# First-layer projections from vocabulary tables and one-hot tokens, without the embedding block

## The chip, the cores and the metric

One core of a Trainium2 chip runs the whole program. The metric is the device time of one execution in microseconds (us): 2208.21 us, the median of three runs (2202.03 to 2213.22).

## What is computed

Eight sequences of 512 tokens pass through a two-layer encoder with banded attention and one global token, then a head with induced attention, then a mixture of experts. The change touches the first lines only:

```python
x = emb[call]                                    # call: 8 x 512 token ids, emb: 128 x 192
for l in range(L):                               # L = 2
    a = _longformer_attn(x, att_mask, Wq[l], bq[l], Wk[l], bk[l], Wv[l], bv[l], Wo[l], bo[l], W, G_IDX)
    x = _ln(x + a, g1[l], beta1[l])
    h = jax.nn.relu(x @ W1[l].T + b1[l]) @ W2[l].T + b2[l]
    x = _ln(x + h, g2[l], beta2[l])
```

Inside the attention the queries, keys and values are `(x @ Wm.T + bm)`, split into 12 heads of 16. In layer 0 a token's row of `x @ Wm.T` depends on its id alone, and there are 128 ids.

## The kernel before

`embed` is a block of its own. SP loads the embedding table and the ids (spread over all partitions, in 8 chunks), DVE casts each chunk and compares it with the partition's number (L219, L221), PE multiplies the one-hot chunk with the table (L247, 64 records of 192 columns), ACT copies the rows to `x0` to `x7` (L256). DVE also builds the key biases `kb`, which SP stores to HBM. All engines then meet (`leave`, `clear`) before the next block.

`tower` runs 16 items: item m is sequence m % 8 in layer m // 8. The work of an item is 24 pairs of heads and tiles, one pair a step, and every engine walks the same list of steps g. Around the pairs lie the pieces of the other items, at fixed offsets p = g - 24 m. The constants in `tower` hold them. For item m:

- A_XT (-19): PE turns x into `xT` (L424, 8 records), ACT copies it (L874).
- A_QK (-18 to -15): one piece of the queries or keys a step, two calls of `matmul` with 512 moving columns in plain f32 (L450, 4 records). ACT evicts it with the bias as the rounded upper part (L882), DVE then forms the lower part (L1010). SP stores it to HBM (L629) and reads it back head by head (`restack`, L653, 12 DMAs) at A_STACK (-12).
- A_V (-5, -4): the values, four calls of 192 columns each (L431, 8 records), evicted by DVE (L1028).
- A_GLOB (-2): POOL copies the global key's columns into `k_st` (L781).
- steps 0 to 23: the scores (L593), the maxima on DVE (L973, two a step), 11 steps later the turned scores (L533, L544) with the exponentials on ACT (L865), then the weighted values (L561); DVE's `gather` (L986 to L996) every 8 steps.
- XB (18), C_STAT to C_X1 (43 to 46), C_UP (47 to 52), C_DOWN (58 to 61), F_STAT to F_FINISH (63 to 66): output projection, layer norms, feed-forward. POOL does the roots of the variances (L730, L732), `xb` (L792), the residual base (L801) and the last scale and shift (L814, L817).

Counted modulo 24, the turn of the next item falls in step 5, its queries and keys in 6 to 9, its values in 19 and 20; the F and C pieces of older items fill steps 15 to 24. Steps named below without an item are such residues. The stretch of 24 steps is called a period; period n holds the pairs of item n and the A pieces of item n + 1. Each engine executes its own list strictly in order. Dense results share a ring of three PSUM banks (`dense`), scores and turned scores have two each.

`fp32r` is f32 with a rounded mantissa. A product of two rounded operands is one PE record, a plain f32 call is two. `q_st`, `k_st` and `qk` are held rounded, the upper and lower parts together giving f32 precision.

## Time and profile before

| | us |
|---|---|
| median of three runs | 2208.21 |
| lowest, highest | 2202.03, 2213.22 |
| profiled execution | 2218.15 |
| its span (first to last instruction) | 2216.3 |
| PE busy in it | 1933.5 (87%) |
| DVE busy | 1344.3 (61%) |
| ACT busy | 881.5 (40%) |
| POOL busy | 790.4 (36%) |

A busy share is the mean over the embedding, 16 items of the tower, the head and the experts. The mean granted clock of TensorE is 0.881 of full speed. The profiled execution is 9.9 us above the median of the runs.

### The profile page before, as it was taken

Reading aid. Unit: us, or ns where it says so; the run is one execution under the profiler, and the core shown is the slowest. Engines: PE = TensorE matmul, PEld = TensorE weight load, DVE = VectorE, ACT = ScalarE, POOL = GpSimd, SP = SyncE. Lnnn points to the kernel's source line nnn. Section 1 sums busy time; section 2 is a strip of 40 time slices with the busy share of each in tenths; the row PEclk is TensorE's granted clock in tenths of the full one; section 3 lists DMA queues with packets and bytes.
Section 4 is the critical chain, followed back from the end, with each engine's and each line's share of the span. In section 5 each row is a group of like instructions: output and inputs, shape, how many; then the busy total and the mean of one; then the engine's idle time right before and its main releaser. Section 6 shows DMA issues by size and latency. Waiting matters only on the chain. (4 is left out here: it accounts for less than half of the span.)

```text
span 2216.3 us, 39247 instructions
## 1 busy us (share of the span) xinstructions
PE 1933.5 (87%) x11961; PEld 1292.7 (58%) x11961; DVE 1344.3 (61%) x4492; ACT 881.5 (40%) x1964; POOL 790.4 (36%) x1118
## 2 busy tenths in 40 slices
PE   6589999999999999999988768888776289999976
PEld 4234555555655556555655446566554179999973
DVE  2345665666655666556662546867765547777757
ACT  2144444444444444444432224656454123333334
POOL 0012322333213333123330221225767735555556
PEclk7579999999999999999987766988767589999995
DMA  6423443234442344423400224532221477677653
GB/s 162 75 49 52 74 73 62 43 45 74 73 67 56 53 72 73 74 45 44 59 21 30 49 67 88 109 67 61 55 62 38 138 241 239 222 230 229 194 164 123
DMA packets 118724, 207.72 MB, mean 94 GB/s; under 512 B 25396, under 2 KB 51510, under 8 KB 117992
## 3 DMA queue, kind: packets, MB, share of 16 engines
q1 hardware_dynamic: 105000, 183.86, 37.7%
q0 software_dynamic: 10176, 17.09, 2.3%
q10 hardware_dynamic: 3344, 4.26, 0.7%
q8 instruction: 102, 1.67, 0.4%
q14 instruction: 102, 0.84, 0.1%
HBM read 147.63 MB, written 64.66 MB: 96 GB/s over the span
## 5 line engine op out<-in xcount | busy, mean ns | idle before, releaser
L973 DVE CUSTOM_DVE_ANT_0 tower_masked<-seam_sbank,tower_band 128x258 f32<-128x258 f32 (+1 forms) x768 | 346.1, 487 | 156.2 <-PE seam_sbank L593 151.4
L2322 POOL DMA_INDIRECT scratch_yt<-experts_y,experts_rows x190 | 185.8, 978 | 182.6 <-DVE experts_y L2464 151.8
L865 ACT ACTIVATE seam_probT<-seam_tbank 128x384 f32<-128x384 f32 (+1 forms) x384 | 146.9, 434 | 239.0 <-PE seam_tbank L544 236.0
L865 ACT ACTIVATE tower_probT<-seam_tbank 128x384 f32<-128x384 f32 (+1 forms) x384 | 146.1, 432 | 159.0 <-PE seam_tbank L544 158.2
L514 PE MATMUL seam_dbank<-tower_oxT,tower_w 96*128 96x512 f32 x384 | 199.0, 642 | 10.7 <-ACT tower_oxT L902 9.2
L593 PE MATMUL seam_sbank<-seam_k_st,seam_q_st 49*128 49x258 f32 (+1 forms) x768 | 165.7, 427 | 27.2 <-POOL seam_k_st L781 14.8
L757 POOL TENSOR_TENSOR tower_glob<-tower_vglob,tower_pglob 128x136 f32<-128x136 f32 x96 | 39.8, 415 | 411.3 <-DVE x L996 209.9
L2380 PE MATMUL experts_ybank<-experts_w,experts_hid 128*128 128x128 f32 x1520 | 185.1, 275 | 0.0
L2368 PE MATMUL experts_hbank<-experts_zT,experts_w 128*128 128x256 f32 x760 | 183.5, 385 | 1.6 <-ACT experts_zT L2404 1.6
L2380 PEld LDWEIGHTS experts_ybank<-experts_w,experts_hid 128*128 128x128 f32 x1520 | 177.2, 192 | 0.1
L2417 ACT ACTIVATE experts_hid<-experts_hbank,experts_w 128x256 f32<-128x256 f32 x190 | 79.8, 471 | 206.6 <-PE experts_hbank L2368 206.6
L533 PE MATMUL seam_tbank<-tower_bandT,tower_identb 128*128 128x128 bf16 (+1 forms) x768 | 130.8, 253 | 29.1 <-ACT tower_probT L865 16.8
L533 PEld LDWEIGHTS seam_tbank<-tower_bandT,tower_identb 128*128 128x128 bf16 x768 | 66.9, 99 | 147.6 <-issue 102.2
L2368 PEld LDWEIGHTS experts_hbank<-experts_zT,experts_w 128*128 128x128 f32 x760 | 139.3, 193 | 17.8 <-issue 2.3
L431 PE MATMUL seam_dbank<-tower_w,tower_hid 128*128 128x192 f32 x768 | 144.7, 339 | 0.0
L1630 POOL DMA_INDIRECT scratch_zs<-induce_z,induce_slot x128 | 127.4, 996 | 35.6 <-issue 34.8
L450 PE MATMUL seam_dbank<-seam_xT,seam_wqk 96*96 96x512 f32 x256 | 132.9, 646 | 7.6 <-ACT seam_xT L874 7.6
L431 PEld LDWEIGHTS seam_dbank<-tower_w,tower_hid 128*128 128x128 f32 x768 | 126.2, 194 | 14.9 <-issue 12.9
L593 PEld LDWEIGHTS seam_sbank<-seam_k_st,seam_q_st 49*128 49x128 f32 x768 | 74.9, 190 | 97.2 <-issue 64.9
L544 PE MATMUL seam_tbank<-seam_q_st,seam_k_st 51*128 51x256 f32 (+1 forms) x768 | 125.2, 321 | 3.8 <-DMA seam_q_st<-tower_low 3.7
L744 POOL TENSOR_TENSOR tower_pglob<-tower_negmax,tower_masked 128x4 f32<-128x4 f32 x192 | 34.5, 204 | 258.3 <-DVE tower_negmax L973 258.2
L514 PEld LDWEIGHTS seam_dbank<-tower_oxT,tower_w 96*128 96x128 f32 x384 | 68.2, 198 | 85.3 <-issue 81.5
(338 smaller groups left out, 3781.0 us busy)
## 6 DMA issues: line engine op xcount, KB each, us to landing
experts_w<-ew SPq DMA_DIRECT2D x95, 578.0 KB
scratch_qk<-seam_qk SPq DMA_DIRECT2D x64, 384.0 KB, 3.6
seam_q_st<-scratch_qk SPq DMA_DIRECT2D x96, 192.0 KB, 8.7
seam_k_st<-scratch_qk SPq DMA_DIRECT2D x96, 192.0 KB, 12.2
experts_rows<-scratch_zs SPq DMA_DIRECT2D x95, 132.0 KB
scratch_kq<-seam_qk SPq DMA_DIRECT2D x8, 1024.0 KB, 5.2
experts_res<-scratch_yt SPq DMA_DIRECT2D x8, 1024.0 KB, 6.8
seam_q_st<-scratch_kq SPq DMA_DIRECT2D x48, 128.0 KB, 4.4
```

Of the source, the lines that this page charges most:

```text
L431: mm = pe.matmul(bank[:, j * D:(j + 1) * D], lhs[:, k, t * P:t * P + P], rhs[:, k, :], start=(k == 0), stop=(k == kts - 1))
L450: mm = pe.matmul(bank[0:DP, :], wqk[layer][:, w, k, c * DP:c * DP + DP], xT[:, k, :], start=(k == 0), stop=(k == KT - 1))
L514: mm = pe.matmul(bank[:, :], w1[:, k, c * P:c * P + P], oxT[:, k, :], start=(k == 0), stop=(k == KT - 1))
L533: pe.matmul(at, identb[:, :], mask, start=True, stop=False, skip_group_check=True)
L544: mm = pe.matmul(bank[:, 0:len(bl) * P], stack(k_st[j], 2 * c + e, ROWS_T)[:, 2 + t * P:2 + t * P + P], stack(q_st[j], 2 * c + e, ROWS_T)[ ...
L593: mm = pe.matmul(bank[:, 0:width(i)], stack(q_st[j], 2 * c + e, ROWS_M)[:, i * P:i * P + P], stack(k_st[j], 2 * c + e, ROWS_M)[:, first_ke ...
L865: turned.copied(act.activation(probT[slot(u, e)][:, 0:n], bank[:, 0:n], ACT.Exp), ("t", u, e))
L973: scores.copied(dve.tensor_tensor_reduce(masked[:, group % 2, e, at:at + width(i)], bank[:, 0:width(i)], band[:, BAND_AT[i]:BAND_AT[i] + w ...
L1630: pool.indirect_dma_start(out=a["zs"], out_offset=bass.IndirectOffsetOnAxis(ap=slot[m % 2][:, t, k:k + 1], axis=0), in_=z[m % 2][:, t, k, ...
L2322: pool.indirect_dma_start(out=a["yt"], out_offset=bass.IndirectOffsetOnAxis(ap=rows[q % ZB][:, h, E:E + 1].bitcast(U32), axis=0), in_=y[q ...
L2368: mm = pe.matmul(bank[:, j * TB:j * TB + TB], w[q % WW][:, W1 + c * P:W1 + c * P + P], zT[q % 2][:, :], start=True, stop=True)
L2380: mm = pe.matmul(bank[:, h * E:h * E + E], hid[q1 % 2][:, c, h * P:h * P + P], w[q1 % WW][:, W2 + c * E:W2 + c * E + E], start=(c == 0), s ...
```

## The change

The block `embed` goes. Everything that it made is made in `tower`, whose list of steps now begins at -27 (FIRST) in place of -19:

- At the start PE multiplies the transposed embedding table with the scaled query and key weights and with the value weights (two tables, 128 ids by 384 and by 192). ACT writes the rounded upper part, DVE the rest, so each table is a pair of rounded arrays; they lie over the weights that they were made from.
- For items 0 to 7 the ids of one sequence are loaded at A_IDS (-27) and turned into a one-hot tile at A_HOT (-25, for item 0 ahead of the steps) on DVE. A query or key piece is then table times one-hot (upper and lower part, contraction over 128 ids), a value tile one-hot times table. There is no turn of x in layer 0.
- x itself is needed for the residual only: POOL fetches its rows from the embedding table in HBM with four indirect DMAs at A_X (-8), 128 rows each.
- The key biases are built by DVE ahead of its steps, stored by SP, and SP waits for that store.
- The rows of ones for `k_st` and `q_st` were DMAs of ACT's queue; now SP issues them. SP's loads of the later weights move from behind A_PAD of item 0 to behind its restack.

All other offsets stay (A_QK and C_UP are now pairs of equal tuples).

```diff
-        self.wqk = [ph.sb(f"wqk{layer}", [P, 2 * KT * D]) for layer in range(LAYERS)]
-        self.wvo0 = ph.sb("wvo0", [P, 2 * KT * D])
+        self.table_qk, wqk0 = both("wqk0", 2 * KT * D)
+        self.wqk = [wqk0, ph.sb("wqk1", [P, 2 * KT * D])]
+        self.table_vo, self.wvo0 = both("wvo0", 2 * KT * D)
...
-        self.xT = ph.sb("xT", [DP, KT, S])
+        self.hot, hot_f32 = both("hot", 2 * S)
+        self.hot_f32 = hot_f32
+        self.xT = hot_f32[0:DP, :].rearrange("p (k q) -> p k q", k=KT)
...
         TILE_ORDER = (0, 1, 3, 2)
-        A_PAD, A_XT, A_QK, A_QG, A_SG, A_NORM = -19, -19, (-18, -17, -16, -15), -13, -10, -9
+        FIRST, A_IDS, A_HOT, A_X, A_PAD, A_XT = -27, -27, -25, -8, -19, -19
+        A_QK, A_QG, A_SG, A_NORM = ((-18, -17, -16, -15), (-18, -17, -16, -15)), -13, -10, -9
...
+            pe.wait_ge(emb_in, 16)
+            pe.wait_ge(wq_scaled, 1)
+            bank = dense.claim(pe, "table_qk")
+            for w in range(2):
+                for k in range(KT):
+                    mm = pe.matmul(bank[:, w * D:(w + 1) * D], embT[:, k, :], wqk[0][:, w, k, :],
+                                   start=(k == 0), stop=(k == KT - 1))
+            dense.filled(mm, "table_qk")
+            pe.wait_ge(loads_in["proj", 0], 32)
+            bank = dense.claim(pe, "table_v")
+            for k in range(KT):
+                mm = pe.matmul(bank[:, 0:D], embT[:, k, :], wvo[0][:, 0, k, :], start=(k == 0), stop=(k == KT - 1))
+            dense.filled(mm, "table_v")
...
-                    if layer:
-                        pe.wait_ge(x_final, m - B + 1)
+                if p == A_XT and layer:
+                    pe.wait_ge(x_final, m - B + 1)
                     for k in range(KT):
                         turn(("xT", m, k), x, k)
...
+                            dense.wait_copied(pe, "table_qk")
+                            pe.wait_ge(hot_ready, m + 1)
...
+                        if layer:
+                            mm = pe.matmul(bank[0:DP, :], wqk[layer][:, w, k, c * DP:c * DP + DP], xT[:, k, :],
+                                           start=(k == 0), stop=(k == KT - 1))
+                        else:
+                            mm = pe.matmul(bank[0:DP, :], table_qk[:, k, w * D + c * DP:w * D + c * DP + DP],
+                                           hot[:, j, :], start=(k == 0), stop=(k == KT - 1))
...
-                    by_rows(("v", m, t), xT, wvo[layer][:, 0, :, :], (2 * t, 2 * t + 1), KT)
...
+                    else:
+                        if t == 0:
+                            dense.wait_copied(pe, "table_v")
+                        by_rows(("v", m, t), hot[:, j:j + 1, :].broadcast_to([P, 2, S]), table_v, (2 * t, 2 * t + 1), 2)
...
+            def load_ids(m):
+                if m >= 2:
+                    dense.take(sp, ("v", m - 2, 1))
+                sp.dma_start(hot_f32[:, m % 2, :].bitcast(I32), a["ids"][:, m * S:(m + 1) * S]).then_inc(ids_in[m % 2], 16)
+
+            sp.dma_start(embT, a["embT"]).then_inc(emb_in, 16)
+            load_queries(0)
+            load_ids(0)
+            sp.dma_start(vocab[:, :], a["iota"]).then_inc(vocab_in, 16)
...
+            load_projections(0)
             sp.dma_start(ident[:, :], a["ident"]).then_inc(ident_in, 16)
-            load_queries(0)
...
+            sp.dma_start(rows_at[:, :, :], a["rows_at"]).then_inc(rows_at_in, 16)
+            sp.dma_start(band[:], a["band"]).then_inc(consts_in, 16)
...
+            for j in range(2):
+                for par in range(2):
+                    p = 64 * par + 3 * DH
+                    sp.dma_start(q_st[j][p:p + 1, :, :].bitcast(F32).rearrange("o c (t q) -> o (c t) q", q=P),
+                                 onesr[:, None, :].broadcast_to([1, H // 2 * NT, P])).then_inc(ones_in, 16)
+            sp.wait_ge(kb_parts, 5)
+            sp.dma_start(a["kb"], kb).then_inc(kb_out, 16)
+            sp.wait_ge(kb_out, 16)
             induced = fore.sync(sp, tower_turned=[("t", PAIRS * n - 1, 1) for n in (ITEMS - 1, ITEMS)])
             for g in STEPS:
                 for m, p in items(g):
+                    if p == A_IDS and 0 < m < B:
+                        load_ids(m)
                     if p == A_PAD:
                         load_pad(m)
                         if m == 0:
                             key_bias(0)
-                            for dst, src in ((headrow, "headrow"), (band, "band")):
-                                sp.dma_start(dst[:], a[src]).then_inc(consts_in, 16)
...
+                                for par in range(2):
+                                    for row in range(64 * par + ROWS_M, 64 * par + ROWS_T):
+                                        sp.dma_start(
+                                            seam.k_st[j][row:row + 1, :].bitcast(F32).rearrange("o (n q) -> o n q", q=86),
...
                                                None, ALU.mult).then_inc(qg_ready, 1)
+                if p == A_X and layer == 0:
+                    for t in range(NT):
+                        pool.indirect_dma_start(
+                            out=xs[m][:, t, :], out_offset=None, in_=a["emb"],
...
                 if p == A_GLOB:
+                    if layer == 0:
+                        pool.wait_ge(x_in[j], 16 * NT * (m // 2 + 1))
...
+                    else:
+                        pool.wait_ge(x_in[j], 16 * NT * (m // 2 + 1))
...
+            bank = dense.take(act, "table_qk")
+            act.activation(table_qk[:, 0, :], bank[:, 0:2 * D], ACT.Copy).then_inc(table_hi, 1)
+            bank = dense.take(act, "table_v")
+            act.activation(table_v[:, 0, :], bank[:, 0:D], ACT.Copy).then_inc(table_hi, 1)
...
+                dve.wait_ge(ids_in[m % 2], 16 * (m // 2 + 1))
+                if m == 0:
+                    dve.wait_ge(vocab_in, 16)
+                ids = hot_f32[:, m % 2, :]
+                dve.tensor_copy(ids, ids.bitcast(I32)).then_inc(hot_cast, 1)
+                dve.wait_ge(hot_cast, m + 1)
+                dve.tensor_scalar(hot[:, m % 2, :], ids, vocab[:, 0:1], None, ALU.is_equal).then_inc(hot_ready, 1)
...
+            def low_table(key, table, n, made):
+                bank = dense.take(dve, key)
+                dve.wait_ge(table_hi, made)
+                dense.copied(dve.tensor_tensor(table[:, 1, :], bank[:, 0:n], table[:, 0, :].bitcast(F32), ALU.subtract),
+                             key)
+
             scale_queries(0)
+            one_hot(0)
+            low_table("table_qk", table_qk, 2 * D, 1)
+            low_table("table_v", table_v, D, 2)
+            key_biases()
```

**PE in item 1's turn and query pieces (steps 5 to 9).** Before, `xT` is the turned x, `sh_ident` the identity:

```order
L593 MATMUL seam_sbank<-seam_k_st,seam_q_st 128x258 x2
L424 MATMUL seam_dbank<-sh_ident,x 96x128 x8
L593 MATMUL seam_sbank<-seam_k_st,seam_q_st 128x386 x2
L450 MATMUL seam_dbank<-seam_xT,seam_wqk 96x512 x2
L593 MATMUL seam_sbank<-seam_k_st,seam_q_st 128x258 x2
L450 MATMUL seam_dbank<-seam_xT,seam_wqk 96x512 x2
```

Now, with `seam_wqk` the table and `seam_hot` the one-hot tile:

```order
L562 MATMUL seam_sbank<-seam_k_st,seam_q_st 128x258 x2
L562 MATMUL seam_sbank<-seam_k_st,seam_q_st 128x386 x2
L414 MATMUL seam_dbank<-seam_hot,seam_wqk 96x512 x2
L562 MATMUL seam_sbank<-seam_k_st,seam_q_st 128x258 x2
L414 MATMUL seam_dbank<-seam_hot,seam_wqk 96x512 x2
```

The turn is gone; the pieces stand in the same steps.

**SP behind item 0's restack.** Eleven loads of constants and weights (`tower_w` the feed-forward weights), then `seam_hot_f`, the place that item 1's ids are loaded to:

```order
L684 DMA tower_headrow<-headrow 12x192
L686 DMA tower_identb<-identb 128x128
L686 DMA tower_bandT<-bandT 128x256
L586 DMA tower_w<-w 96x1536
L586 DMA tower_b1c<-b1c 128x6
L586 DMA tower_w<-w 128x1152
L586 DMA tower_rows<-rows 128x384
L586 DMA seam_wqk<-wqk 96x768
L586 DMA tower_cols<-cols 96x8
L586 DMA tower_wvo<-wvo 96x768
L586 DMA tower_rows<-rows 128x960
L644 DMA seam_hot_f<-ids 128x512
```

Before, these loads stood ahead of item 0's stores (L629) and restack (L653); now they stand behind both and behind eight rows of ones, and the ids of item 1 come last.

**DVE ahead of item 0's first maxima.** `seam_hot` is item 1's one-hot tile:

```order
L1042 COPY tower_vglob<-seam_dbank 128x204
L1048 COPY tower_pgT<-seam_dbank 128x48
L1107 CAST seam_hot_f<-seam_hot_f 128x512
L1109 TENSOR_SCALAR seam_hot<-seam_hot_f,tower_vocab 128x512
L975 ISA tower_masked,tower_negmax<-seam_sbank,tower_band 128x258
```

The cast and the comparison of item 1's ids are new, and stand ahead of the first maxima.

**POOL where one item ends and the next prepares (steps 15 to 18).** Before, `tower_rstd` is the root, `x` the item's rows:

```order
L732 TENSOR_TENSOR tower_rstd<-tower_rstd,tower_half 128x4
L744 TENSOR_TENSOR tower_pglob<-tower_negmax,tower_masked 128x4 x2
L814 TENSOR_TENSOR x<-x,tower_rows 128x768
L817 TENSOR_TENSOR x<-x,tower_rows 128x768
L792 TENSOR_TENSOR tower_xb<-x,seam_rows 128x768
```

Now:

```order
L729 TENSOR_SCALAR tower_rstd<-tower_mv 128x4
L731 TENSOR_TENSOR tower_rstd<-tower_rstd,tower_half 128x4
L776 DMA x<-emb,tower_rows_at 128x192 x4
L743 TENSOR_TENSOR tower_pglob<-tower_negmax,tower_masked 128x4 x2
L822 TENSOR_TENSOR x<-x,tower_rows 128x768
L825 TENSOR_TENSOR x<-x,tower_rows 128x768
L800 TENSOR_TENSOR tower_xb<-x,seam_rows 128x768
```

The four gathers of a coming item stand between the root and the last scale and shift of an item before it.

## Rows read from the trace of the kernel before

**Rows 1.** The page: its first line, and TensorE's granted clock in 40 slices.

```profile
span 2216.3 us, 39247 instructions
...
PEclk7579999999999999999987766988767589999995
```

**Rows 2.** Windows: stretch, length, busy us of each engine, clock, DMA share, GB/s.

```profile
24.40:44.00 19.60, 10.61 (x21) 3.82 (x19) 3.41 (x6) 3.81 (x6) 0.00 (x0) 0.66 0.92 239
48.50:70.00 21.50, 7.20 (x23) 6.14 (x22) 2.97 (x7) 0.77 (x2) 0.33 (x2) 0.50 0.94 110
...
475.27:543.59 68.32, 67.09 (x424) 39.12 (x424) 42.74 (x155) 29.56 (x76) 20.04 (x38) 1.00 0.37 60
460.57:475.24 14.67, 14.07 (x99) 9.48 (x99) 12.66 (x45) 6.73 (x18) 12.19 (x11) 1.00 0.10 13
491.32:504.57 13.25, 13.25 (x74) 6.03 (x70) 6.84 (x23) 7.33 (x16) 0.77 (x3) 1.00 0.22 61
```

**Rows 3.** Timeline of PE, one period of layer 0: start, length, instruction.

```profile
463.33 1.57 PE L431 MATMUL seam_dbank<-seam_wvo,seam_xT 96*128 96x192 f32 x8
464.73 0.28 PE L533 MATMUL seam_tbank<-tower_bandT,tower_identb 128*128 128x128 bf16 x2
...
491.32 1.08 PE L424 MATMUL seam_dbank<-sh_ident,x 128*96 128x128 f32 x8
492.24 0.38 PE L533 MATMUL seam_tbank<-tower_bandT,tower_identb 128*128 128x256 bf16 x2
...
493.58 1.88 PE L450 MATMUL seam_dbank<-seam_xT,seam_wqk 96*96 96x512 f32 x4
495.30 0.38 PE L533 MATMUL seam_tbank<-tower_bandT,tower_identb 128*128 128x256 bf16 x2
```

**Rows 4.** Timeline of PE: rounded-operand products, 512 and 128 columns.

```profile
517.93 1.65 PE L460 MATMUL seam_dbank<-seam_qk,seam_qg 96*128 96x512 f32 x6
...
1268.11 0.66 PE L1321 MATMUL seam_tbank<-seam_q_st 50*128 50x128 f32 x8
```

**Rows 5.** Timeline of DVE in the first query step.

```profile
494.74 0.42 DVE L996 TENSOR_TENSOR x<-tower_glob,tower_orec 128x256 f32<-128x256 f32 x1
496.29 0.75 DVE L1010 SCALAR_TENSOR_TENSOR seam_qk<-seam_dbank,tower_cols,seam_qk 96x512 fp32r<-96x512 f32 x1 [1.12 <-ACT seam_qk L882]
```

**Rows 6.** Timeline of POOL and DVE in steps 17 to 22.

```profile
459.98 1.82 POOL L814 TENSOR_TENSOR x<-x,tower_rows 128x768 f32<-128x768 f32 x1 [3.09 <-DVE x L961]
...
466.13 1.04 POOL L732 TENSOR_TENSOR tower_rstd<-tower_rstd,tower_half 128x4 f32<-128x4 f32 x1
...
468.34 1.25 DVE L961 TENSOR_SCALAR x<-x,tower_mv,tower_rstd 128x192 f32<-128x192 f32 x4
...
471.83 1.82 DVE L996 TENSOR_TENSOR x<-tower_glob,tower_orec 128x256 f32<-128x256 f32 x1
```

**Rows 7.** The page, part 5: indirect DMAs issued by POOL in a later stage.

```profile
L1630 POOL DMA_INDIRECT scratch_zs<-induce_z,induce_slot x128 | 127.4, 996 | 35.6 <-issue 34.8
```

**Rows 8.** Timeline of the start: SP's issues, the first scores, an early query piece.

```profile
13.80 0.28 SPq L209 DMA_DIRECT2D scratch_kb<-embed_kb  x1
...
24.77 1.58 SPq L636 DMA_DIRECT2D seam_k_st<-scratch_kb  x2
...
40.53 4.22 SPq L629 DMA_DIRECT2D scratch_qk<-seam_qk  x4
...
48.46 1.25 SPq L653 DMA_DIRECT2D seam_q_st<-scratch_qk  x3
...
70.48 0.58 PE L593 MATMUL seam_sbank<-seam_k_st,seam_q_st 49*128 49x258 f32 x2 [14.78 <-POOL seam_k_st L781]
71.07 0.43 DVE L973 CUSTOM_DVE_ANT_0 tower_masked<-seam_sbank,tower_band 128x258 f32<-128x258 f32 x1 [15.12 <-PE seam_sbank L593]
...
80.63 3.70 PE L450 MATMUL seam_dbank<-seam_xT,seam_wqk 96*96 96x512 f32 x4 [0.27 <-ACT seam_xT L874]
```

**Rows 9.** DMA issues from 0 to 110 us: KB of each, us to landing.

```profile
tower_w<-w SPq DMA_DIRECT2D x2, 576.0 KB, 6.3
```

214 lines of the change are left out of this document (90 added, 124 removed).

## The prediction

> **What bounds the kernel now.** The page comes first: the profiled execution took 2218.15 us (span 2216.3), 9.9 above the median of 2208.21, and the granted clock is at full speed (9) through most of the tower, but low in the first slices [rows 1]. I make the sum as a saving against the profiled execution and take it off the median. The windows come next: in one period of layer 0 PE works 67.09 of 68.32 us at clock 1.00, DVE 42.74, ACT 29.56, POOL 20.04 [rows 2]. PE bounds a period, so what PE loses there is worth up to its full length. But the shares differ by stretch: over steps 17 to 22 DVE works 12.66 of 14.67 us and POOL 12.19, over steps 5 to 9 DVE 6.84 of 13.25 [rows 2]. The timeline of the start is read last: the first scores come at 70.48, when PE had waited 14.78 us for `k_st` [rows 8]; nothing there is bound by PE. So there are two questions: what PE sheds in the periods and how much of it DVE and POOL let through, and what the new start does to the first maxima.
>
> **PE's part in a steady period.** Removed: the turn, 0.92 us from its start to the next mask (491.32 to 492.24), four query and key pieces of 1.72 (493.58 to 495.30) and two value pieces of 1.40 (463.33 to 464.73) [rows 3]. Added: a piece is two one-record products of 512 columns. Six such took 1.65 us, so 0.275 each and 0.55 a piece; it saves 1.17, four save 4.7 [rows 4]. A value piece is four records of 192 columns. No row of before has a rounded product of 192 columns with a full set of weights. The bounds are 0.083 (eight of 128 columns in 0.66) and 0.275 (512 columns) [rows 4]; I take 0.14, by the nearer width, so 0.56 a piece and 0.84 saved, twice 1.7. In all 0.92 + 4.7 + 1.7 = 7.3 us of PE work go, and 59.8 of 67.09 stay.
>
> **How much comes through.** Over steps 5 to 9 PE would need 13.25 - 5.6 = 7.65 us. DVE needs there 6.84 plus the last eviction of 0.75 that falls behind the stretch, 7.6 [rows 2, 5]. Two engines of equal load that wait for each other every step (scores for free banks, maxima for scores, the eviction for ACT's) do not run at 7.65; in step 6 `gather` stands in DVE's list ahead of the eviction as well [rows 5]. I take 9.05, so 4.2 saved, between 5.6 (no wait) and 2.8 (half lost). Steps 17 to 22 are worse. DVE has 2.0 us of air there [rows 2], and POOL gets the gathers: an indirect DMA holds it for 0.996 us and 0.27 pass before the next (34.8 over 128), so four take 5.1 [rows 7]. They stand ahead of the last scale (L814), which had waited 3.09 for DVE; that cover hides 3.1, and 2.0 come through. The next root (L732) ended at 467.17 and the normalisation that needs it started at 468.34 [rows 6], a cover of 1.2, so the normalisation comes 0.8 later while PE wants its result 1.7 earlier. Of the value pieces' 1.7 us I keep 0.4, between 0 and 1.7. What is late next is the turn of the normalised x (C_X1), which waits for it. The ids of later items, one cast and one comparison a period on DVE (0.9, two passes over 512 columns like the ones around them), fall in step 23 where DVE has room; SP issues their load two steps earlier, behind a restack that is over by then. Saved in a steady period: 4.2 + 0.4 = 4.6. The A pieces of items 3 to 7 lie in such periods (2 to 6), so 5 x 4.6 = **23 us**.
>
> **A rule that speaks against the gathers.** DVE's product in `gather` (L996) took 1.82 us beside POOL's arithmetic [rows 6], and 0.42 in a step where POOL stood still [rows 5]. The Trainium skill (SBUF — State Buffer, section "SBUF: two separate sides") says that DVE operations with two SBUF inputs and GpSimd operations take a shared pair of ports exclusively, for the whole instruction, and that DMAs issued from POOL need it to write their descriptors. By that rule, the trace agrees for POOL arithmetic; no row of before shows DMA issues beside tower work. It gives a rival, below.
>
> **The first two periods.** The clock is at half speed to beyond 100 us [rows 1, 2]. An early piece takes 3.70 [rows 8] and becomes 1.10 (twice 0.55), four save 10.4; the turn 1.8; the values twice 1.7 = 3.4. Of these 15.6 I keep 12 in period 0, since one pair of maxima, one eviction and the waits between cost a step about 2 us whatever PE does (ends 8 and 15). In period 1 the same pieces were PE's densest work ahead of item 0's output projection; without them the clock may rise only with that, and the other f32 work of the period runs longer. I take 2 saved, between -6 and +6.
>
> **The start.** Gone: the embedding and the meeting of engines behind it. Item 0's stores went out at 40.53, the restack 7.9 later at 48.46, the first scores 22.0 after that [rows 8]. Now SP stores `kb` when DVE has built it; that was 13.80 [rows 8], and DVE has fewer one-hots but waits for the weights of the tables, so I take 14.5. Add 1.8 (estimate) for its landing and 1.9 for SP's next three issues (two of them 1.58 [rows 8]): 18.2. DVE's four evictions end by then too, as two of the three banks of `dense` first hold tables. Stores, landing and restack as before: 18.2 + 7.9 + 22.0 = 48.1, **22 us earlier**. PE's table products and ACT's two copies lie inside this. The eight rows of ones for `k_st` go from ACT's queue to SP's, behind the restack, and nothing waits for them before step 11.
>
> But the maxima do not start at 48.1. SP's loads of later weights, with the rows of ones 2607 KB (two of them 576 KB each [rows 9], the rest by their shapes), now queue behind the restack, and item 1's ids (256 KB) behind them; and DVE has item 1's one-hot ahead of the first maxima. The restack fills the DMA engines to its end (share 0.94, 110 GB/s) [rows 2]; the loads then run at the 239 GB/s of the earlier loads [rows 2]: 2863 KB or 2.93 MB, by 239 GB/s 12.3 us. Ids at 60.4, cast and comparison 0.9, first maxima at 61.3 against 71.07 [rows 8]: **10 saved** of 22. Ends: 5 (loads at half that rate) and 22 (ids not late).
>
> **Sum:** 10 + 12 + 2 + 23 = 47; 2218.15 becomes 2171.2, and the median 2208.2 - 47 = **2161 us**. Items 8 to 15, head and experts change by nothing: they are only earlier. Their cover is that no instruction of theirs changed.
>
> **Rivals.**
> 1. *The ids are not late* (the DMA engines take the loads beside the restack, which moves only 110 GB/s). For it: 110 is less than half of 239. Against: share 0.94. Then the start saves 22: 2149. Chance 0.12.
> 2. *All of PE's saving comes through*: 7.3 in place of 4.6, five times, 13.5 more: 2147. Against it DVE's 12.66 of 14.67. Chance 0.08.
> 3. *POOL and DVE lock each other out*: each gather's issue stops DVE for its length, 4.0 a period, in a stretch with 2.0 of air. Another 2 to 4 lost a period with the 0.4 gone: some 3 x 6 = 18, 2179. This is the rule's case. Chance 0.12.
> 4. *The clock is lost in the thinner stretches of layer 0*, but only there; the periods then save nothing (2 + 23 gone, period 0 keeps half): 10 + 6 = 16 saved, 2192. Chance 0.09, 0.02 of it ending within 0.5%.
> 5. *The products are not one record each* (the change does not do what it says): the start and six turns alone: 10 + 6 x 0.9 = 15, 2193. Against it every rounded product of the trace [rows 4]. Chance 0.03.
> 6. *Slower, by the clock*: with DVE as pace-maker PE idles a little in every step and the granted clock falls to 1.2 GHz, as it does between 48.5 and 70 with PE busy a third and elsewhere in the first 150 us [rows 1, 2]. Each us of PE work at half clock costs one us. The point from which this decides is 47 / 6 = 8 of the 59.8 us a period. If the 7.65 of steps 5 to 9 and the 13 of steps 17 to 22 both run cold, less 5 that waits take up, a period costs 16 more, six 94: 2255. For it: the first 150 us. Against: PE stays busy for 59.8 of 63.7 us in a period. Chance 0.05.
>
> **How the numbers follow.** My forecast has 0.51 (its own range 2146 to 2176). 0.5% is 11 us, about what a measurement of this kernel can tell. Faster: forecast and rivals 1, 2, 3, 5 and 0.07 of rival 4, 0.93; within 0.5%: 0.02; slower: 0.05. The range takes in rivals 1 to 3 with the unknown costs (start 5 to 22, steady period 2.8 to 7.3) and leaves out the rest: 2137 to 2183.
>
> **What would show it.** First scores near 48 and PE then idle until the first maxima near 60, with DVE waiting for `seam_hot<-ids`; new query pieces of about 0.55 and value pieces of about 0.56 at full clock; periods 2 to 6 of 63.7 us in place of 68.3, with PE idle in steps 6 to 8 (waiting for DVE's maxima) and at the turn of C_X1 (for the normalisation, that for POOL's root); clock 1.00 in them. Wrong it would be if first scores and first maxima stand together (rival 1), if DVE operations beside gathers grow to 1 us or more (rival 3), if the clock in periods 2 to 6 is under 0.9 (rivals 4, 6), or if layer 1's periods change at all.

## The result, and the profile after

The changed kernel took 2198.0 us (median of 9 runs, 2183.9 to 2228.8), the kernel before 2208.2 beside it; the ratio is 0.9933, 95% interval 0.9904 to 0.9961. So 15 us were saved by the ratio (10 by the medians) where 47 were forecast. The ratio leaves out one execution of the nine, of 2228.8 us, which fell in a slower state at a granted clock of 0.851. The profiled execution took 2200.65 us, with a span of 2198.8, 17.5 less than before [rows 1].

The page: its first line, TensorE's granted clock in 40 slices, and in part 5 the turned scores (L513, before L544) with PE's idle time ahead of them.

```profile
span 2198.8 us, 38712 instructions
...
PEclk6578999999999999999997857787667589999995
...
L513 PE MATMUL seam_tbank<-seam_q_st,seam_k_st 51*128 51x256 f32 (+1 forms) x768 | 127.9, 328 | 18.5 <-DMA seam_q_st<-tower_low 18.4
```

The last number is new: PE waits 18.4 us in all for the *low rows*. They hold turned maxima of scores (tile `low`), made from step 16 on, and SyncE (SP, the engine that issues most DMAs) copies them into `q_st` (`lower`). It was 3.7 in the same row of the page before. Of the 18.4, 4.86 fall in period 0, 5.66 in period 1 and 7.1 in periods 2 to 6 (0.77, 1.72 and 0.3 before).

**The start** did what was forecast. Timelines of PE and DVE (bracket: idle time before, and what ended it):

```profile
46.92 0.58 PE L562 MATMUL seam_sbank<-seam_k_st,seam_q_st 49*128 49x258 f32 x2 [20.73 <-POOL seam_k_st L787]
59.57 0.69 PE L562 MATMUL seam_sbank<-seam_k_st,seam_q_st 49*128 49x386 f32 x2 [12.07 <-DVE tower_negmax L975]
```
```profile
57.78 0.43 DVE L1107 CAST seam_hot_f<-seam_hot_f 128x512 f32<-128x512 int32 x1 [31.35 <-DMA seam_hot_f<-ids]
58.65 0.42 DVE L975 CUSTOM_DVE_ANT_0 tower_masked<-seam_sbank,tower_band 128x258 f32<-128x258 f32 x1
```

First scores at 46.92, first maxima at 58.65 against 71.07 [rows 8]: 12.4 us earlier, and DVE held up by item 1's ids.

**Steps 5 to 9 of a steady period** did so too. Timeline of PE, scores of steps 5 to 9 and two query pieces; a piece's row is 0.70 us long where it was 1.88 [rows 3]:

```profile
405.53 0.44 PE L562 MATMUL seam_sbank<-seam_k_st,seam_q_st 49*128 49x386 f32 x2
...
406.49 0.71 PE L414 MATMUL seam_dbank<-seam_hot,seam_wqk 128*96 128x512 f32 x2
...
409.11 0.38 PE L502 MATMUL seam_tbank<-tower_bandT,tower_identb 128*128 128x256 bf16 x2 [0.41 <-ACT seam_probT L867]
409.64 0.45 PE L562 MATMUL seam_sbank<-seam_k_st,seam_q_st 49*128 49x386 f32 x2 [0.15 <-DVE tower_negmax L975]
...
414.27 0.44 PE L562 MATMUL seam_sbank<-seam_k_st,seam_q_st 49*128 49x386 f32 x2
```

From the scores of step 4 to those of step 9, read off the same timeline, it is 10.7 us in each of the periods 2 to 6, and was 15.1: 4.4 saved.

**Steps 19 to 22** gave it back. Timeline of PE there, and windows as in [rows 2] (stretch, length, busy time of PE, of its weight loads, of DVE, ACT and POOL, then clock, DMA share, GB/s):

```profile
441.08 0.69 PE L388 MATMUL seam_dbank<-seam_wvo,seam_hot 128*128 128x192 f32 x4
441.99 0.27 PE L502 MATMUL seam_tbank<-tower_bandT,tower_identb 128*128 128x128 bf16 x2 [0.22 <-ACT seam_probT L867]
442.19 0.44 PE L562 MATMUL seam_sbank<-seam_k_st,seam_q_st 49*128 49x386 f32 x2
444.70 0.58 PE L513 MATMUL seam_tbank<-seam_q_st,seam_k_st 51*128 51x256 f32 x2 [2.07 <-DMA seam_q_st<-tower_low]
445.22 1.17 PE L388 MATMUL seam_dbank<-seam_wvo,seam_hot 128*128 128x192 f32 x4
...
452.90 1.51 PE L381 MATMUL seam_dbank<-sh_ident,x 128*96 128x128 f32 x8
```
```profile
436.00:440.00 4.00, 4.00 (x30) 2.73 (x23) 3.35 (x11) 0.87 (x4) 3.38 (x6) 1.00 1.15 139
440.00:444.00 4.00, 2.42 (x18) 1.61 (x16) 3.39 (x17) 0.66 (x2) 3.92 (x3) 0.95 0.62 154
444.00:448.00 4.00, 3.29 (x20) 2.15 (x24) 2.02 (x10) 1.27 (x4) 3.00 (x6) 0.50 0.00 2
448.00:452.00 4.00, 4.00 (x25) 1.38 (x17) 1.82 (x8) 0.64 (x2) 2.62 (x2) 0.50 0.00 0
452.00:456.00 4.00, 3.44 (x21) 2.89 (x20) 3.41 (x11) 2.96 (x7) 3.78 (x7) 0.77 0.01 2
```

PE waits 2.07 us for the low rows, and then works at 0.50 of its clock (1.2 of 2.4 GHz) for some 10 us: the same value piece takes 0.69 before the wait and 1.17 after it. From the scores of step 18 to those of step 23 it was 12.7 to 13.1 us (mean 12.8), now it is 13.1 to 17.6 (mean 16.0): 3.2 of the 4.4 go back. The wait and the clock can be told apart here: period 6 keeps the clock and takes 13.1 with a wait of 1.24 us, the four periods in which the clock falls take 15.7 to 17.6 (mean 16.75), with waits of 0.5 to 2.1. Measured from the scores of step 4 in period 2 (215.85 before, 200.52 now) to those in period 7 (558.00 and 536.66), a period was 68.43 us and is 67.23: 1.2 saved where 4.6 were forecast.

**Why the low rows are late** is seen in SyncE's timeline. Before:

```profile
442.65 1.25 SPq L653 DMA_DIRECT2D seam_q_st<-scratch_qk  x3
...
458.77 2.71 SPq L663 DMA_DIRECT2D seam_q_st<-tower_low  x4
```
```profile
465.22 0.29 PE L544 MATMUL seam_tbank<-seam_q_st,seam_k_st 51*128 51x256 f32 x2
```

After:

```profile
421.64 1.25 SPq L622 DMA_DIRECT2D seam_q_st<-scratch_qk  x3
...
436.52 2.74 SPq L632 DMA_DIRECT2D seam_q_st<-tower_low  x4
```

The restack is twelve DMAs. By the landing records of the two traces the last of them lands 20.2 to 21.4 us after the first issue in periods 2 to 6, before and after; the low rows, issued at 15 to 16, land at 21.6 to 23.1 before (mean 22.2) and at 22.3 to 23.5 after (mean 22.9). PE came for them 22.6 us after the restack's first issue before (465.22 - 442.65), and now comes at 21.0 (444.70 - 2.07 - 421.64; 21.0 to 21.8 over the five periods). A transfer that hardly anything waited for (0.3 us, once in the five periods) had at most 1 us to spare. So PE comes 1.2 us sooner on average, and the rows land 0.7 us later. The later landing is not the restack's: behind its end they land 2.2 us on average, where it was 1.1.

### The profile page after: what moved, and what is told of

Same layout as the page of the kernel before. It is cut to its first block and busy times, and to the rows that moved or that the text cites. A ratio compares the mean times of both kernels' runs of the same rounds, so it can differ in the third digit from the quotient of the medians.

```text
span 2198.8 us, 38712 instructions
## 1 busy us (share of the span) xinstructions
PE 1889.3 (86%) x11717; PEld 1269.4 (58%) x11717; DVE 1343.5 (61%) x4494; ACT 866.2 (39%) x1934; POOL 822.0 (37%) x1150
## 5 line engine op out<-in xcount | busy, mean ns | idle before, releaser
L562 PE MATMUL seam_sbank<-seam_k_st,seam_q_st 49*128 49x258 f32 (+1 forms) x768 | 167.4, 431 | 48.1 <-DVE tower_negmax L975 26.8
L483 PE MATMUL seam_dbank<-tower_oxT,tower_w 96*128 96x512 f32 x384 | 194.1, 629 | 9.8 <-ACT tower_oxT L904 8.1
L2410 PEld LDWEIGHTS experts_hbank<-experts_zT,experts_w 128*128 128x128 f32 x760 | 139.6, 194 | 17.6 <-issue 2.3
L513 PE MATMUL seam_tbank<-seam_q_st,seam_k_st 51*128 51x256 f32 (+1 forms) x768 | 127.9, 328 | 18.5 <-DMA seam_q_st<-tower_low 18.4
L388 PEld LDWEIGHTS seam_dbank<-tower_w,tower_hid 128*128 128x128 f32 x768 | 126.5, 194 | 14.7 <-issue 12.8
L1721 ACT ACTIVATE seam_probT<-seam_tbank 128x512 f32<-128x512 f32 x128 | 69.6, 597 | 121.4 <-PE seam_tbank L1363 77.5
```

The costliest lines, as they stand in the source:

```text
L388: mm = pe.matmul(bank[:, j * D:(j + 1) * D], lhs[:, k, t * P:t * P + P], rhs[:, k, :], start=(k == 0), stop=(k == kts - 1))
L483: mm = pe.matmul(bank[:, :], w1[:, k, c * P:c * P + P], oxT[:, k, :], start=(k == 0), stop=(k == KT - 1))
L513: mm = pe.matmul(bank[:, 0:len(bl) * P], stack(k_st[j], 2 * c + e, ROWS_T)[:, 2 + t * P:2 + t * P + P], stack(q_st[j], 2 * c + e, ROWS_T)[ ...
L562: mm = pe.matmul(bank[:, 0:width(i)], stack(q_st[j], 2 * c + e, ROWS_M)[:, i * P:i * P + P], stack(k_st[j], 2 * c + e, ROWS_M)[:, first_ke ...
L2410: mm = pe.matmul(bank[:, j * TB:j * TB + TB], w[q % WW][:, W1 + c * P:W1 + c * P + P], zT[q % 2][:, :], start=True, stop=True)
```

## The experiments

Periods 2 to 6 of each run's profiled execution: their mean length, the mean from the scores of step 18 to those of step 23, PE's waits for the low rows in all five, and the time that the clock is at one half (in how many of them). The ratio is to the kernel before on the same chip; the runs e1 to e5 share a chip, as do f1 to f4, g1 to g4 and h1 to h4, so ratios compare well within such a four and less well across them. The other columns come from one execution each.

```
kernel                  ratio (95%)              period  18-23  waits  half clock
before                  1                        68.4    12.8    0.3    0 (0)
after                   0.9933 (0.9904-0.9961)   67.2    16.0    7.1   34 (4)
e1_gathers              0.9894 (0.9862-0.9925)   67.3    16.1    3.0   44 (5)
e2_ids                  0.9894 (0.9852-0.9936)   68.3    17.1    9.0   48 (5)
e4_both_ids1            0.9802 (0.9755-0.9848)   66.8    15.6    5.9   34 (4)
e5_twice                0.9944 (0.9910-0.9977)   68.1    16.8   10.1   38 (4)
f1_low_act              0.9963 (0.9934-0.9993)   68.2    17.0   10.6   44 (5)
f2_all_low_act          0.9813 (0.9771-0.9855)   68.2    16.1    5.3   48 (4)
f3_all_twice            0.9825 (0.9780-0.9869)   66.3    15.1    4.2   24 (3)
f4_before_low_act       1.0005 (0.9979-1.0031)   68.5    12.9    0.8    0 (0)
g1_split                0.9882 (0.9844-0.9920)   66.0    14.8    0     27 (3)
g2_all_split            0.9838 (0.9801-0.9874)   68.7    16.6    0     61 (5)
g3_all_split_twice      0.9766 (0.9732-0.9800)   63.9    12.7    0      0 (0)
g4_before_half_v        1.0004 (0.9977-1.0032)   68.6    12.9    0.7    3 (1)
h1_split_twice          0.9774 (0.9742-0.9807)   63.9    12.7    0      0 (0)
h2_all_split_qk_twice   0.9770 (0.9737-0.9804)   64.9    12.7    0      0 (0)
h3_before_split         0.9941 (0.9910-0.9972)   68.3    12.7    0      0 (0)
h4_all_split_v18        0.9810 (0.9773-0.9848)   66.6    15.0    0     34 (4)
```

**First four: what holds the low rows back.**

e1_gathers:
```diff
-  A_X = -8
+  A_X = -20          # item 0 keeps -8
```


> Edit: the four gathers of x are issued at step 4 of an item's period instead of step 16 (item 0 keeps its place). Theory A (the gathers share the DMA engines with the restack, 5.8% of their time from 420 to 456 us, some 2 us, so the rows of seam_q_st that carry the low maxima land late): PE's wait on them, 1.2 to 2.1 us in periods 2 to 6 (2.07 us at 444.70), is under 0.3 us. If the wait also is what lets the granted clock fall at steps 20 to 23, those steps return from 15.3 to about 11 us and the kernel gains 15 to 20 us: about 2180. Theory C (only PE comes to the wait sooner, by what the value piece has shed, and the rows land when they land): the wait stays within 0.5 us of what it was, the time at 2198. Theory D (the clock falls because the value pieces are short, with or without the wait): the wait goes, steps 20 to 22 still show the clock at one half, and the gain is at most the waits, 6 us.

e2_ids:
```diff
-  A_IDS = -27
+  A_IDS = -44        # item 1 keeps -27
```


> Edit: from item 2 on, the token ids (256 KB, read 128 times over) are loaded at step 4 of an item's period instead of step 21, so nothing follows the low rows in SyncE's queue. Theory B (the load, issued 0.1 us behind the low rows, holds up their landing): PE's wait of 1.2 to 2.1 us goes, and with it up to 15 to 20 us. Theory A and C: the wait stays as it was, 7.4 us in all, and the time within 0.3% of 2198.

e4_both_ids1: both edits, with item 1's ids at -44 too.

> Edit: gathers at step 4, ids at step 4, and with them the ids of item 1 ahead of the 2607 KB of later weights. First maxima: at 47 to 49 us instead of 58.65, since the one-hot tokens of item 1 no longer wait for their ids until 57.8 us: 10 us less. Beyond that, by theory A or B the waits on the low rows go (and by A with the clock's fall, 15 to 20 us): 2170 in all; by theory C or D the gain is the 10 us at the start and at most 6 us of waits: 2183 to 2188.

e5_twice:
```diff
-                    for k in range(kts):
+                    for k in list(range(kts)) * times:      # times=2 for layer 0's values
```


> Edit: each of the two value pieces of a layer 0 item runs its products twice into the same bank, so that a piece takes 1.3 to 1.4 us of PE instead of 0.69; all else is as in the changed kernel. Theory D (the clock falls because PE's work thins out at steps 19 to 22): the clock stays at 1.00 there, steps 20 to 23 fall from 15.3 to about 12, and although PE does 1.4 us more per item the kernel is 8 to 12 us faster, about 2188. Theory A with the clock following the wait: PE comes to the low rows 0.7 us later, so the wait of 2.07 us shrinks to about 1.4, the clock still falls in the periods where the wait is longest, and the time stays within 4 us of 2198. Theory C: the same.

Theory A held for a part: with the gathers away the waits fall from 7.1 to 3.0, in two of the five periods there is none, and the low rows land 0.9 us behind the restack's end (1.1 in e4), where it is 2.2 with the gathers beside them (2.1 in e2). But the clock falls in those as well, so it needs no wait on the low rows. Theory B fell (9.0 us of waits). By their ratios neither e1 nor e2 can be told from the changed kernel. e4's first maxima stand at 49.34, 9.3 us earlier than in the changed kernel, as expected for the ids; its waits are still 5.9, since the restack itself ends later (at 21.2 to 21.8). The rest of its expectation, the periods, did not come by theory A. Its ratio is better than those 9.3 us alone: by period 2 it is 19.3 us ahead of the changed kernel (181.19 against 200.52), and the other 10 come in periods 0 and 1, where its two waits are 3.9 us shorter together and the clock is at one half for 54 us in place of 75. A doubled value piece took 1.14 us, 0.45 more than a single one and not the 0.7 of the expectation. In e5 the waits grew, and its 0.9944 is no gain over the changed kernel; yet one period kept the clock through a wait of 1.6 us, while e1 lost it with none. Neither wait nor thinness alone explains that.

**Second four: another queue.** f1_low_act (the helper `lower` takes the engine):
```diff
+                quad = quad_at(g, LOWER + 1)
+                if quad is not None and quad % QUADS == 1:
+                    lower(act, quad)
```


> Edit to the changed kernel: the four transfers of low maxima that come at step 17 (the quad whose turned scores wait at step 19) are issued by ScalarE instead of SyncE, whose queue has the restack's twelve ahead of them. In the runs so far they land 21.2 to 23.7 us after the restack's first issue, 0.2 to 2 us behind the restack's own last landing, whatever else was moved, and PE, which came at 22.6 us in the kernel before, now comes at 21.0. Theory E (they stand in line behind the restack in one queue): on their own queue they land about 6 us after their issue, as the gathers do that run beside the restack, that is by 22 us less than 0.3 later than PE asks, and the waits of 5.7 to 9.4 us in all over 170 to 591 us fall under 2. Theory A2 (the DMA engines themselves are full, whichever queue): landing and waits stay. On the clock: if the fall at steps 19 to 23 follows the wait, it goes too and the ratio to before is near 0.984; by theory D (it falls because the value pieces are short) it stays in most periods and the ratio is 0.991.

f2_all_low_act is e4 with this edit, f3_all_twice is f2 with e5's, f4_before_low_act the kernel before with it.

> Edit: ScalarE issues the low maxima of step 17, and the gathers and all ids loads come at step 4 (item 1's ids ahead of the weights). Theory E with the clock following the wait: first maxima of item 1 at its one-hot tokens' pace (10 us saved against the changed kernel), waits gone, clock 1.00 from 200 to 600: ratio 0.968 to 0.973. Theory D: waits gone, but steps 19 to 23 still cold in 4 to 5 of the periods, ratio 0.976 to 0.980.

> Edit: the kernel of the run f2_all_low_act with each value piece of layer 0 run twice (0.7 us more of PE per piece, 1.4 per item). Theory D (the short value pieces let the clock fall): the clock stays at 1.00 in every period from 200 to 600 us, each period is 3 us or more shorter than a cold one of f2, less 1.4: 5 to 10 us faster than f2. If the clock follows the wait, f2 is already warm and this is 8 to 10 us slower than f2.

> Edit to the kernel before: the same four transfers issued by ScalarE. There PE asks for the low rows 22.6 us after the restack's first issue and they land at 21.6 to 23.1, so they hide with 0 to 1 us to spare: theory E expects landing some us earlier and a time within 0.3% of before, since nothing waited. If the landings in the kernel before were held back by PE rather than the other way round, nothing changes either; a loss of over 0.3% would mean that ScalarE's 2.6 us of issuing stand in the exponentials' way.

Theory E fell. Timelines of SP, ACT and PE in f2, where neither gathers nor ids are near:

```profile
268.92 1.25 SPq L633 DMA_DIRECT2D seam_q_st<-scratch_qk  x3
```
```profile
284.14 2.63 ACTq L365 DMA_DIRECT2D seam_q_st<-tower_low  x4
```
```profile
291.84 0.38 PE L524 MATMUL seam_tbank<-seam_q_st,seam_k_st 51*128 51x256 f32 x2 [1.61 <-DMA seam_q_st<-tower_low]
```

From the restack's first issue to the landing it is 22.9 us with a queue of its own (21.8 to 23.9 over the five periods), as with SyncE's. In the changed kernel the DMA engines show no room at that point (share 1.15 in the window from 436 us, above). The Trainium skill (DMA: Bandwidth & Descriptors, section "Issuing engines are not separate DMA queues") says that DMAs of all issuing engines run on the same sixteen DMA engines and interleave. The trace agrees that the issuing engine makes no difference, with 22.9 us. In f1 the ids, no longer behind the low rows, came right behind the restack (issued 5.5 to 7.4 us after its first issue); the waits were 10.6 us, and whether the ids made them so was not tested apart. That part of my edit was not foreseen. f3 was expected to hold the clock in every period and did in two of five; its ratio cannot be told from f2's. f4's time is as expected, but its low rows land no earlier either (20.6 to 23.4).

**Third four: less ahead of the low rows.** g1_split holds back the last three of the restack's transfers, which nothing reads before the item's first scores:
```diff
-                        restack(m)
+                        restack(m, 0, 3 if m else 4)
...
                     lower(quad)
+                for m, p in items(g):
+                    if m and p == -7:
+                        restack(m, 3, 4)
```


> Edit to the changed kernel: of the restack's twelve transfers the last three (the keys of the second half, needed at the item's first scores) are issued behind the low maxima of step 17 instead of ahead of them, in every item but the first. In the nine runs so far the low rows land 21.2 to 24.9 us after the restack's first issue, whichever queue they are on, because the DMA engines are full with the restack until 20 to 22 us. Theory F (the restack's transfer time sets when the low rows land, and the work that PE shed lies between them): with nine of twelve ahead, 15 to 16 us of transfers, the low rows land at about 19 to 20 us, before PE asks at 21.0, and PE's waits on them go under 1 us in all from 200 to 600. The three last land by 26 us, before the item's first scores at 33. With the clock following the wait: ratio 0.982 to 0.985. If the clock falls at steps 19 to 23 all the same (theory D): 0.989 to 0.992.

g2_all_split is e4 with the split, g3_all_split_twice is g2 with e5's edit. g4_before_half_v is the kernel before with `KT if layer else 1` in its value pieces; it leaves out half of the values' sum in layer 0.

> Edit: the same split, with the gathers and the ids at step 4 and the ids of item 1 ahead of the weights (kernel e4_both_ids1). Theory F: no wait on the low rows from 200 to 600. Ratio 0.968 to 0.974 if the clock stays at 1.00 then, 0.975 to 0.980 if it still falls in most periods (theory D).

> Edit: kernel g2_all_split with each value piece of layer 0 run twice, 0.09 to 0.7 us more of PE per piece (on record it took 0.7). Theory D: no fall of the clock between 200 and 600 us, where g2 has three or more; the kernel is within 0.4% of g2, since 1.4 us more per item stand against 3 us less per cold period. If g2 shows no fall either, this is 8 us slower than g2.

> Edit to the kernel before: the value pieces of layer 0 leave out the second half of their sum (half the products), so that a piece takes about 0.8 us instead of 1.57; nothing else differs: queries and keys, gathers, embedding and start are those of before. What PE sheds, 1.5 us per item, lies between the restack and the turned scores of step 19. Theory F: PE then waits for the low rows 0.3 to 1 us where it waited 0 to 0.3, so of 1.5 us at most 1 comes through. Theory D: the clock, 1.00 from 200 to 600 us in before, now falls at steps 19 to 23 in some of the periods, and the kernel gains nothing or loses up to 10 us: ratio 0.998 to 1.004. Without D it gains 4 to 9 us: 0.996 to 0.998.

Theory F held: the low rows land 18.5 to 20.3 us after the restack's first issue, and no wait on them is left in periods 2 to 6 of g1, g2 or g3. Yet the clock falls in three of the five periods in g1 and in all five in g2, whose ratio of 0.9838 is worse than both ranges that were expected: no wait on the low rows is needed for the fall. And there is a new wait. PE, and DVE at the same place:

```profile
211.32 0.27 PE L502 MATMUL seam_tbank<-tower_bandT,tower_identb 128*128 128x128 bf16 x2 [0.22 <-ACT seam_probT L873]
...
212.92 0.27 PE L502 MATMUL seam_tbank<-tower_bandT,tower_identb 128*128 128x128 bf16 x2 [0.22 <-ACT seam_probT L873]
214.22 0.58 PE L562 MATMUL seam_sbank<-seam_k_st,seam_q_st 49*128 49x258 f32 x2 [1.03 <-DVE tower_negmax L981]
```
```profile
211.13 1.14 DVE L957 BATCH_NORM_STATS2 tower_st<-x 128x6 f32<-128x192 f32 x4
212.30 0.38 DVE L961 BATCH_NORM_AGGREGATE tower_mv<-tower_st 128x2 f32<-128x6 f32 x4
212.60 0.52 DVE L1039 TENSOR_TENSOR seam_v<-seam_dbank,seam_rows 128x384 f32<-128x384 f32 x1
213.04 0.55 DVE L981 CUSTOM_DVE_ANT_0 tower_masked<-seam_sbank,tower_band 128x386 f32<-128x386 f32 x1
```

At step 20 DVE's statistics (1.5 us) and the value eviction (0.52) stand ahead of the maxima that free the banks. So the value pieces' saving comes to nothing here, clock or no clock: steps 18 to 20 take 1.55 + 2.70 = 4.25 us with short value pieces (g4, g1 and g2, in every period), 2.05 + 2.20 = 4.25 in the kernel before, and 1.63 + 2.61 = 4.24 in g3 with the pieces run twice. The doubled products cost nothing, and with them the clock does not fall in these periods: g3 stands at 0.9766 where g2 has 0.9838 (same chip; a closer match was expected), and its periods are 63.9 us. Windows over periods 2 to 6 as a whole, of the changed kernel, g2 and g3:

```profile
200.52:536.66 336.14, 316.81 (x1993) 183.35 (x1991) 214.85 (x784) 141.99 (x365) 120.38 (x200) 0.95 0.41 70
172.89:516.52 343.63, 328.28 (x1992) 187.68 (x1991) 215.04 (x784) 143.13 (x365) 116.62 (x196) 0.91 0.37 67
177.83:497.27 319.44, 304.31 (x2032) 179.68 (x2031) 216.48 (x784) 141.91 (x365) 116.94 (x196) 1.00 0.39 72
```

That confirms the effect of PE's work on the clock, theory D; whether the place matters it leaves open. g4 sheds the value work alone and the clock falls once in five periods, for 3 us: with the long query and key pieces of before, short value pieces alone hardly lower it.

**Last four: what holds the clock, and is this the whole account.** h1_split_twice is the changed kernel with g1's and e5's edits and no other. h2_all_split_qk_twice is g2 with
```diff
-                    for k in range(KT):
+                    for k in list(range(KT)) * (1 if layer else 2):      # query and key pieces
```
h3_before_split is the kernel before with g1's edit. h4_all_split_v18 is g2 with `A_V = (-6, -4)`.

> Edit to the changed kernel: the split of g1_split and the doubled value pieces of e5_twice together, start, gathers and ids as in the changed kernel. g1 had no wait on the low rows and a cold stretch in 4 of 6 periods, e5 the waits and a cold stretch in 3. If wait and thin value pieces both feed the clock's fall, neither is left: no cold stretch from 200 to 600 us, periods of 64.0 to 64.4 us, ratio 0.974 to 0.981, which is the forecast's 0.979 (2161 to 2208). If the gathers at step 16 hold something up that the split doesn't mend, periods stay above 66.

> Edit: kernel g2_all_split with the four query and key pieces of layer 0 run twice (steps 6 to 9, 0.5 us each, 2 us per item) and the value pieces once. Theory G (what counts is PE's work in steps 18 to 20, next to where the clock falls): it still falls in most of the periods, 5 of 6 in g2, and the time is 8 to 14 us above g2. Theory H (the sum of PE's work over the period counts): no fall, time near g3_all_split_twice.

> Edit to the kernel before: the split of the restack alone. PE there asks for the low rows 22.6 us after the restack's first issue and they landed at 20.6 to 23.4, with hardly a wait; the split lands them by 20. Nothing waited, so the time is within 0.3% of before: the ratios of g1 to g3 then owe nothing to a gain that before could have had as well.

> Edit: kernel g2_all_split with the first value piece moved from step 19 to step 18, in every item. In g2 PE waits 1.03 us at step 20 for VectorE, which has the statistics (1.5 us) and the first value eviction (0.52 us) ahead of the maxima of step 19. Theory I (this VectorE chain took over from the low rows and keeps the value pieces' 1.0 to 1.7 us from coming through; with its wait PE is thin and the clock falls): the wait falls to about 0.5 us, the steps 19 and 20 take 0.5 us less per item, and the clock falls in fewer than 5 of 6 periods; ratio 0.974 to 0.982. If the wait is not what matters, the clock falls as in g2, ratio 0.982 to 0.986.

h1 gives 0.9774 where the forecast was 2161 / 2208 = 0.979, and periods of 63.9 us where it was 63.7. h2 speaks against theory G: extra work in steps 6 to 9 (a piece takes 1.17 us in place of 0.70, 1.9 more an item), some 30 us earlier, goes with a clock that does not fall at steps 19 to 23 in any of the five periods, though the waits there stay. Its ratio, 0.9770, was taken on another chip than g2's. Windows of the two kernels with short value pieces, first g2, then h2 at the same distance from the item's end, over steps 19 to 22:

```profile
208.00:214.00 6.00, 4.75 (x34) 3.50 (x34) 5.33 (x24) 2.07 (x7) 5.84 (x6) 0.96 0.69 101
214.00:220.00 6.00, 5.78 (x30) 2.49 (x31) 3.41 (x15) 1.49 (x4) 3.57 (x5) 0.50 0.01 3
```
```profile
212.15:218.15 6.00, 4.87 (x35) 3.61 (x34) 5.30 (x23) 2.07 (x7) 5.84 (x6) 1.00 0.67 100
218.15:224.15 6.00, 5.29 (x46) 3.15 (x46) 5.50 (x19) 3.71 (x9) 3.78 (x5) 1.00 0.01 1
```

PE's busy time around the fall is much the same in both (4.75 and 4.87 of 6 us); only g2 goes to one half. Busy time near the place does not tell the two apart. Over periods 2 to 6 as a whole h2 reads:

```profile
176.10:500.74 324.64, 309.63 (x2032) 181.90 (x2030) 216.48 (x784) 143.20 (x365) 117.10 (x196) 1.00 0.40 71
```

h3 missed its expectation: the split gives the kernel before 0.6% too. Its periods 2 to 6 stay as they were (68.3 against 68.4); period 2's scores of step 4 come 3.8 us earlier (212.01 against 215.85), where the kernel before had waited 1.72 us for the low rows in period 1. That is no proof that the split gave them: f4, with the same start and a wait of 1.62 there, reaches that point at 227.59, since the clock is at one half for 94 us in its periods 0 and 1 and for 63 in the kernel before. Where the 0.6% comes from is open. So a part of the ratios of g1 to g3 and of h1, h2 and h4, up to 0.6 points, is the split's own and would have been there to have in the kernel before. h4 shortens steps 18 to 20 from 4.25 to 3.80 us, as theory I had it, and moved the wait rather than took it: a period that keeps the clock is 63.9 us long, as in g1. PE now waits 8.4 us for ACT's exponentials and 3.3 for DVE between 190 and 510 us (5.3 and 5.5 in g2), and the clock falls in four periods of five.

## Why the prediction was wrong, by its own steps

In the profiled executions 17.5 us were saved where 47 were forecast. Of the 29.5 that lack, 8.7 are lost ahead of period 2, 17.0 in periods 2 to 6 (18 in steps 18 to 23, less the 1 that steps 5 to 9 saved beyond the forecast), and 3.8 behind layer 0.

- *The start, 10 saved.* Right in mechanism and size: 12.4. First scores at 46.92 (48.1 forecast), ids late; e4 shows the price of the ids, 9.3 us. Rival 1 did not happen.
- *Periods 0 and 1, 12 + 2 saved.* Too high: with the start, 24 were to be saved by period 2, and its scores of step 4 come 15.3 us earlier (200.52 against 215.85). The waits for the low rows grew by about as much: 4.86 and 5.66 us in periods 0 and 1, where it was 0.77 and 1.72, 8.0 more. In h1, which has no such wait, 31.7 are saved by then (184.14). How the clock shares in these two periods was not separated; kernels with the start of before reach period 2 between 212.01 (h3) and 227.59 (f4), so 15.3 is one reading among such.
- *PE's part, 7.3 shed.* Right in the sum: PE is busy for 304.31 / 5 = 60.9 us a period in g3, 0.9 of it the doubling, so 60.0 of 67.1 stay (forecast 59.8). The rows of single pieces are longer than forecast, 0.70 and 0.69 us against 0.55 and 0.56, because length divided by number is no fixed price: two records of 512 columns take 0.70 and four 1.17 (h2), so 0.235 for each one more, and the six in 1.65 of [rows 4] fit that with 0.23 for the row. The products are one record each, so rival 5 did not happen.
- *How much comes through, steps 5 to 9, 4.2.* Right: 4.4, with two waits of 0.4 for ACT and one of 0.15 for DVE as the only ones.
- *How much comes through, steps 17 to 22, 0.4.* **This step failed.** In place of 0.4 saved, the period that kept the clock lost 0.3 (13.1 against a mean of 12.8), so 0.7 a period, some 3.5 us over five. I looked for what bounds that stretch in the busy times of DVE and POOL and never at the transfers: the restack, whose 20 to 22 us run below it, is what the low rows land behind, and the gathers, which I priced on POOL alone, put another 1.1 us on their landing. Of the value pieces' saving nothing came through, and 0.5 to 2.1 us of waiting a period stood in its place. Without that wait (g1, g3) the stretch takes 12.7 in a period at full clock, 0.1 saved: DVE's statistics and eviction take the rest. POOL's gathers held it for 4.8 us (5.1 forecast) and its last scale came late as forecast, but no engine waited for that in the rows read.
- *Clock 1.00 in periods 2 to 6, put at nothing in the sum.* **This step failed, and it cost the most**: 34 us at one half in four of the five periods, which take 2.6 to 4.5 us longer in steps 18 to 23 than the one that kept the clock, some 14 us in all (less the part of it that is longer waits). h1 and g3 show it from the other side: neither wait nor fall, and 63.9 us. I weighed the clock only as a rival, and from thin stretches; that it might not hold with 7 us less PE work in a period was not in the sum. Rival 4 said that the clock would be lost in layer 0 (2192, chance 0.09); with rival 5 (2193, not what happened) it comes nearest to the time, 2208.2 x 0.9933 = 2193. But the thin steps 5 to 9 keep their clock of 1.00; it is lost in steps 19 to 22.
- *Rival 3, POOL and DVE locked.* Not seen: beside the gathers DVE's four normalisations took 1.25 us together, as without them [rows 6]. No DVE product of two SBUF operands stands in that stretch, so its own case was not tried.
- *Rival 6*, slower by the clock, had the right cause and too large a size: in the changed kernel the fall lasts 7 to 10 us in a period (24 in one of g2 and 27 in one of f2), and never reaches steps 5 to 9.
- *Layer 1's periods unchanged.* Held: 21.3 us are saved at the end of period 6 (536.66 against 558.00), and 21.5 at POOL's cast for the last item (1069.93 against 1091.46). Of these, 17.5 are left at the end; where the other 4 went stays open.

h1 gives the counter-proof for the steady periods: with the wait and the clock's fall taken away, each saves 4.5 us (68.4 to 63.9), where 4.6 were forecast, all but 0.1 of it in steps 5 to 9. That its whole comes out at the forecast's ratio is partly chance, since up to 0.6 points are the split's own (h3). What exactly makes the clock fall stays open: it fell without any wait for the low rows (e1, g1, g2), it was kept once through a wait of 1.6 us (e5), and more work on PE kept it once those waits were gone (g3, h1, h2).

## What to carry to other kernels

When PE work is taken out between the issue of a long transfer and the first use of something that lands behind it, compare the two times, even if nothing waits there yet: at most 1 us was spare here, and no row of waits shows that. Another queue did not help the small transfer past the restack (f2); fewer bytes ahead of it did (g1). A kernel that holds the full clock only just can lose in the clock what it gains in work, so ask for each piece shed whether another engine lets it through: the value pieces' did not come through at all, and PE's work there was worth more as work than as time. A clock of 1.00 in the kernel before is a term of the sum like any other, and needs a reason why it stays.

## What the runs showed of the hardware that had not been expected

- TensorE's clock fell to one half with PE idle for no more than 0.22, 0.22 and 1.03 us in steps 19 and 20 (g2), and stayed at full speed with nearly the same waits when PE had 1.9 us more work in steps 6 to 9 (h2, which waits 6.2 us for DVE between 190 and 510 us, g2 5.5). What decides it was not settled.
- Products repeated for no result made a kernel faster (g3 at 0.9766, g2 at 0.9838, same chip, the intervals just apart).
- A small transfer on a queue of its own (four of 4 KB) landed 0.7 us behind the restack on the other queue (22.9 and 22.2 us after that one's first issue, f2).
- Products of rounded operands with 128 weights of 128 rows and 192 columns took 0.69 us for four and 1.14 for eight (after, g3), so 0.11 for each one more; with 512 columns and 96 weights 0.70 for two and 1.17 for four (after, h2), so 0.235.
